# A decoder layer whose attention rows are loaded as 24 groups of 3 instead of 3 groups of 24

**Trace summary.** How to read it: one execution, slowest core, us unless ns; L and a number is a source line. 1 busy time by engine, 2 the same in 40 slices (tenths; PEclk the granted TensorE clock), 3 DMA queues, 4 the chain that set the end, 5 groups by cost and what they waited for, 6 DMA issues and landing times. The chain is left out here.

```text
span 515.8 us, 8903 instructions
## 1 busy us (share of the span) xinstructions
PE 320.4 (62%) x3096; PEld 216.5 (42%) x3096; DVE 315.8 (61%) x697; ACT 251.2 (49%) x466; POOL 178.3 (35%) x179
## 2 busy tenths in 40 slices
PE   0653573768387743732726678969999976931037
PEld 0322342555255531621515455636666654410037
DVE  7561652776466652331727648767988863688982
ACT  1334453675567530703537246545777764692230
POOL 7332635654665460622617102112711120122200
PEclk9975566778777776575857699999999997985559
DMA  7231341224122424130233113435434200000002
GB/s 248 80 89 79 105 110 78 81 98 119 79 80 97 117 88 115 52 104 26 64 93 91 23 47 80 112 79 144 116 90 101 52 3 0 0 0 0 0 1 81
DMA packets 49163, 38.94 MB, mean 76 GB/s; under 512 B 37312, under 2 KB 42304, under 8 KB 49120
## 3 DMA queue, kind: packets, MB, share of 16 engines
q1 hardware_dynamic: 49120, 38.39, 25.7%
HBM read 28.15 MB, written 10.22 MB: 74 GB/s over the span
## 5 line engine op out<-in xcount | busy, mean ns | idle before, releaser
L963 POOL TENSOR_TENSOR S_score<-S_score,S_recip 128x768 f32<-128x768 f32 x32 | 58.0, 1814 | 122.0 <-ACT S_recip L919 121.7
L809 PE MATMUL banks<-S_krows,S_qrows 78*128 78x128 bf16 x128 | 16.9, 274 | 62.3 <-DMA S_krows<-rows_self 38.8
L973 POOL TENSOR_SCALAR_AFFINE_SELECT S_score<-S_score 64x512 f32<-64x512 f32 x64 | 42.5, 664 | 6.9 <-POOL S_score L963 0.2
L1317 DVE TENSOR_REDUCE C_rowmax<-banks 128x4 f32<-128x512 f32 x64 | 43.9, 685 | 1.2 <-PE banks L1153 0.3
L1167 PE MATMUL banks<-early,S_recip 128*128 128x128 f32 x256 | 42.4, 289 | 1.5 <-ACT S_oT L934 1.3
L1239 ACT ACTIVATE C_probT<-banks 128x512 f32<-128x512 f32 x64 | 38.2, 597 | 8.0 <-PE banks L1167 6.8
L809 PEld LDWEIGHTS banks<-S_krows,S_qrows 78*128 78x128 bf16 x128 | 12.0, 124 | 67.6 <-DMA S_krows<-rows_self 40.8
L1231 ACT ACTIVATE S_recip<-banks,C_rowmax 128x128 f32<-128x128 f32 x64 | 23.7, 371 | 32.1 <-DVE S_recip L1326 32.0
L1025 DVE RECIPROCAL S_rden<-banks 128x16 f32<-128x16 f32 x16 | 4.1, 258 | 57.3 <-PE banks L872 57.3
L905 ACT ACTIVATE S_recip<-banks,eps_scaled 128x768 f32<-128x768 f32 x32 | 28.7, 898 | 20.0 <-PE banks L818 19.7
L872 PE MATMUL banks<-early,S_oT 128*128 128x128 f32 x32 | 8.2, 345 | 48.7 <-ACT S_oT L934 48.7
(11 more groups left out here) (170 smaller groups left out, 879.6 us busy)
## 6 DMA issues: line engine op xcount, KB each, us to landing
S_krows<-rows_self SPq DMA_DIRECT2D x32, 288.0 KB
S_qrows<-rows_self SPq DMA_DIRECT2D x16, 288.0 KB
S_qrows<-rows_cross SPq DMA_DIRECT2D x48, 96.0 KB
S_krows<-rows_cross SPq DMA_DIRECT2D x48, 96.0 KB
rows_self<-P_self_part SPq DMA_DIRECT2D x32, 128.0 KB, 2.6
rows_cross<-P_cross_part SPq DMA_DIRECT2D x32, 128.0 KB, 3.5
x_sb<-in_x SPq DMA_DIRECT2D x4, 256.0 KB, 6.2
context<-in_ctxT SPq DMA_DIRECT2D x4, 256.0 KB, 4.4
```

The source lines that it names most:

```text
L809: nc.tensor.matmul(p_s[:, A_LO, i, :, :], qrows[s][:, h, :], krows[s][:, :, h, 0:HALF], start=True, stop=True)
L963: pool.tensor_tensor(s, s, recip[:, n % 2, :, :, :], ALU.mult).then_inc(mul_done, 1)
L973: pool.affine_select(out=part, in_=part, compare_op=ALU.is_ge, fill=MASKED, base=0, pattern=[[0, 2 * PAIRS], [-1, HALF]], channel_multipli ...
L1317: dve.tensor_reduce(rowmax[n % 2][:, :], p_s[n % 2][:, :, :], AX.X, ALU.max).then_inc(max_done, 1)
```

**Old kernel.**

| what | value |
|---|---|
| time, median of 3 runs | 521.15 us (521.12 to 523.35) |
| profiled execution: its own time / its span | 517.85 us / 515.8 us |
| busy: PE / VectorE / ScalarE / GpSimd | 320.4 / 315.8 / 251.2 / 178.3 us |
| TensorE clock granted, mean | 0.778 |
| self loads: q x16 and k x32, each / norm rows x32, each | 288 KB / 24 KB |
| cross loads: q x48 and k x48, each | 96 KB |
| first score matmuls of self / of cross attention | 44.4 us / 286.3 us |
| first self load issued (L777) | 29.2 us |
| last score matmul of cross-attention | 414.8 us |
| ScalarE at L589 (high part of a cross projection) waiting for the store | 43.8 us in all, 4 times, longest 16.9 us |

**Task.**

```python
x = x + self_attention(layernorm(x))                 # rotary q and k, causal
x = x + cross_attention(layernorm(x), ctx, ctx)      # biases, band |i - j| <= 64
x = x + ffn(layernorm(x))                            # fake-quantised, width 384

# self-attention scores
dist2  = qn[:, None] + kn[None, :] - 2 * qk
scores = qk * qk / (dist2 + EPS) * scale
# cross-attention scores
scores = qk / sqrt(8)
```

**Patch.** The source of each stacked load is described as 24 rows (stride one row), each of 3 copies or parts, where it was 3 x 24. The same rows are loaded, and row 3d + r of the stack now holds what row 24r + d held, for q and k alike. Cross-attention's three loads of 24 rows for q and three for k become one of 72 rows each. The cross parts get a second set of buffers, taken in turn.

```diff
-            "cross": [sb(f"cross_part{p}", [128, 1, GT], bf16) for p in range(PARTS)]}
+            "cross": [[sb(f"cross_part{p}{s}", [128, 1, GT], bf16) for s in range(2)] for p in range(PARTS)]}
...
             n = cross_jobs.index((K, g))
-            if n:
-                other, before = cross_jobs[n - 1]
+            if n >= 2:
+                other, before = cross_jobs[n - 2]
                 eng.wait_ge(stored[other][before], all_stored[other])
+
+    def part_of(K, g, p):
+
+        return part["self"][p] if K == "self" else part["cross"][p][cross_jobs.index((K, g)) % 2]
...
# self-attention, load
-        sp.dma_start(qrows[s][0:PROD, :, :], bass.AP(rows.tensor, q.offset, [[0, PARTS], [line, QROWS], [1, line]])).then_inc(rows_in[s], 16)
+        sp.dma_start(qrows[s][0:PROD, :, :], bass.AP(rows.tensor, q.offset, [[line, QROWS], [0, PARTS], [1, line]])).then_inc(rows_in[s], 16)
         for copy in range(2):
             sp.dma_start(krows[s][0:PROD, copy, :, :],
-                         bass.AP(rows.tensor, k.offset, [[HD * line, PARTS], [line, QROWS], [1, line]])).then_inc(rows_in[s], 16)
+                         bass.AP(rows.tensor, k.offset, [[line, QROWS], [HD * line, PARTS], [1, line]])).then_inc(rows_in[s], 16)
...
# cross-attention, load
-    per_batch = 6 * 16
+    per_batch = 2 * 16
...
-        for r in range(PARTS):
-            q0 = r * QROWS
-            sp.dma_start(qrows[s][q0:q0 + QROWS, :, :], t["rows_cross"][b, 0, 0:QROWS, :, :]).then_inc(rows_in[s], 16)
-            sp.dma_start(krows[s][q0:q0 + QROWS, 0, :, :], t["rows_cross"][b, 1, r * HD:r * HD + QROWS, :, :]).then_inc(rows_in[s], 16)
+        rows, line = t["rows_cross"], H * S
+        q, k = rows[b, 0, 0:QROWS, :, :], rows[b, 1, 0:QROWS, :, :]
+        sp.dma_start(qrows[s][0:PROD, :, :], bass.AP(rows.tensor, q.offset, [[line, QROWS], [0, PARTS], [1, line]])).then_inc(rows_in[s], 16)
+        sp.dma_start(krows[s][0:PROD, 0, :, :], bass.AP(rows.tensor, k.offset, [[line, QROWS], [HD * line, PARTS], [1, line]])).then_inc(rows_in[s], 16)
```

More of the change, by code:

```diff
@@ L297, in project @@
     ways = {"self": 2, "ctx": 1, "xq": 1}
-    home = {"self": "self", "ctx": "cross", "xq": "cross"}
     cross_jobs = [(K, g) for K, g in JOBS if K != "self"]
@@ L385, in store @@
         def store(K, g):
-            rows, sides, parts = rows_of[K], sides_of[K], part[home[K]]
+            rows, sides = rows_of[K], sides_of[K]
             for p, done in enumerate((high_done, middle_done, low_done)):
@@ L389, in store @@
                     sp.wait_ge(done[K], ways[K] * g + n + 1)
-                    src = parts[p][:, n, :].rearrange("p (b s) -> p b s", b=GB)
+                    src = part_of(K, g, p)[:, n, :].rearrange("p (b s) -> p b s", b=GB)
                     for slot in (p, p + PARTS) if s == 1 and copied[p] else (p,):
@@ L470, in remainder @@
             dve.scalar_tensor_tensor(out=rest["cross"][:, :], in0=ps[:, SPARE_BANK, :], scalar=t["bk" if K == "ctx" else "bq"],
-                                     in1=part["cross"][0][:, 0, :], op0=ALU.add, op1=ALU.subtract).then_inc(rest_done[K], 1)
+                                     in1=part_of(K, g, 0)[:, 0, :], op0=ALU.add, op1=ALU.subtract).then_inc(rest_done[K], 1)
         def add_v(g):
@@ L570, in middle @@
             r = rest["self"][:, n, :] if K == "self" else rest["cross"][:, :]
-            act.activation(part[home[K]][1][:, n, :], r, ACT.Copy).then_inc(middle_done[K], 1)
+            act.activation(part_of(K, g, 1)[:, n, :], r, ACT.Copy).then_inc(middle_done[K], 1)
         def high_norms(g):
@@ L588, in high @@
                 act.wait_ge(q_ready[K], g + 1)
-                act.activation(part["cross"][0][:, 0, :], ps[:, SPARE_BANK, :], ACT.Identity, bias=t["bk" if K == "ctx" else "bq"]).then_inc(high_done[K], 1)
+                act.activation(part_of(K, g, 0)[:, 0, :], ps[:, SPARE_BANK, :], ACT.Identity, bias=t["bk" if K == "ctx" else "bq"]).then_inc(high_done[K], 1)
                 return
@@ L609, in low @@
             r = rest["self"][:, n, :] if K == "self" else rest["cross"][:, :]
-            pool.tensor_tensor(part[home[K]][2][:, n, :], r, part[home[K]][1][:, n, :], ALU.subtract).then_inc(low_done[K], 1)
+            pool.tensor_tensor(part_of(K, g, 2)[:, n, :], r, part_of(K, g, 1)[:, n, :], ALU.subtract).then_inc(low_done[K], 1)
         def bias_x(g):
```

**After the run.** New time over old: 0.848, so faster.

The changed kernel takes 442.24 us (median, 441.33 to 443.49) against 521.13 us: the ratio is 0.848, 95% interval 0.845 to 0.852. That is 79 us less.

A forecast was written before the change was run, and what follows sets the result against it. It took slow self loads, with ScalarE's store waits, to bound self-attention: 521 - 84 (self-attention) - 7 (first load) = 430 us, 8 times in 10 between 408 and 455.

The forecast's parts named there:

- the load was longer than the compute of a batch: Self-attention before: one load costs about 11.4 us, against 9.0 us for a batch of two unhindered units.
- it would hide at the rate of the cross loads: Self-attention: at 213 GB/s a load takes 4.3 us and hides in the 9 us of a batch.
- the first load would land about 7 us sooner: Start of self-attention: the first load takes 4.3 us where it took 11.4, saving about 7 us.
- cross-attention would not move: Cross stage: no gain expected, since its loads keep their shape, with two issues in place of six.
- The step that was mis-sized: Self-attention: 4.5 us a unit plus 0.2 us projection work, 4.7 x 32 = 150 us against 234: 84 us less.
- ScalarE and VectorE to become the limit: After the change these two engines would bound the kernel; no size given, the term known least.
- A reading that was wrong beside the sum: Self-attention before: TensorE idle 79.6 us before score matmuls for loads, another 25.7 and 23.2 us for ScalarE.
- The rival: Self loads: outer dimension not choosing engines, repeated row reads slow on one bank; 1 us more per load, 535 us; slower: 0.01.

**Why the kernel is faster, and where the prediction was right and wrong.**

**The main cause.** A self load before was a transfer with an outer dimension of 3, and it ran on three of the 16 DMA engines: with compute idle the DMA share was 0.20, at 80 GB/s. With an outer dimension of 24 the share is 0.74 to 0.78, twelve engines, at about 200 GB/s. A batch needs 912 KB, 11.7 us at the first rate, and the transfer can start only when its buffer has been read, and shares its engines with stores. A batch took 15.1 us (234.1 / 15.5) before and takes 10.8 us (167.1 / 15.5) now that the loads are hidden; with two sets of cross parts and the old loads it took 13.4, and TensorE waited for 12 of the 16 loads. With the shape of the self loads alone changed, the kernel took 460.2 us of 521.1, 61 of the 79 us: the slow load is the main cause. It is the shape of the transfer and not the order of the rows: with the rows in their old order, in transfers of 24, it took 458.2 us. With 17 + 7 outer rows in the new order it took 717.3 us, at a share of 0.06, one engine.

The idle time of TensorE's matmuls shows where the time of self-attention went. The page of the kernel before has

```profile
L809 PE MATMUL banks<-S_krows,S_qrows 78*128 78x128 bf16 x128 | 16.9, 274 | 62.3 <-DMA S_krows<-rows_self 38.8
L872 PE MATMUL banks<-early,S_oT 128*128 128x128 f32 x32 | 8.2, 345 | 48.7 <-ACT S_oT L934 48.7
```

The waits for loads fell from 38.8 to 3.8 us. Those for ScalarE fell from 23.2 to 5.3 us before the first scores of a unit and from 48.7 to 33.9 us at the matmuls that read `S_oT`. That is 35.0 and 32.7 us less, together about the 67.0 us by which self-attention got shorter. With the shape of the self loads alone changed these waits were 2.9, 11.0 and 41.5 us: all of the first part and 19.4 of the 32.7 us went with the loads, because ScalarE itself stood behind a store that they held up, as the second cause tells.

TensorE's granted clock over self-attention rose from 0.68 to 0.75 along with this, and its busy time there fell by 6.8 us. No run separates what that gave.

The Trainium skill, "DMA: Bandwidth & Descriptors", section "Why a DMA increments its semaphore by 16 and not by 1", states that a transfer of this kind, issued by SyncE, runs on the largest number of engines up to 16 that divides the outermost dimension of both sides, and on the lowest-numbered ones. By that, 3 rows against 72 give 3, 24 against 72 give 12, and 17 against 51 give 1. The traces agree: 0.20, 0.74 to 0.78 and 0.06 are 3, 12 and 1 of 16 within the reading. That they are the lowest-numbered engines no run here shows.

**The second cause.** ScalarE waited 43.8 us for the store of the last cross projection before. Two sets of buffers alone gave 488.6 us, 33 us less; on top of the new load shape they gave 18 us (460.2 to 442.2). Part of that wait was the loads' doing, since with the load shape alone it fell to 20.9 us. The longest wait in the kernel before shows how. SyncE issued a load at 221.20 to 224.22 us and the store from 224.27 us on; in the timeline ScalarE's next instruction is

```profile
237.73 0.69 ACT L589 ACTIVATE P_cross_part<-banks,late 128x512 bf16<-128x512 f32 x1 [16.88 <-DMA rows_cross<-P_cross_part]
```

and in the windows of that stretch (DMA share and GB/s stand last) the share is first that of load and store together, and then that of three engines:

```profile
228.00:230.00 2.00, 0.00 (x0) 0.00 (x0) 0.00 (x0) 0.00 (x0) 0.00 (x0) 0.50 0.64 180
230.00:232.00 2.00, 0.00 (x0) 0.00 (x0) 0.00 (x0) 0.00 (x0) 0.00 (x0) 0.50 0.20 80
```

The tail at 0.20 lasts until 237 us, and only then does ScalarE go on. I read this as the store's share on those three engines standing behind the load that uses only those; the trace names no engine, but the wait falling by half with the loads reshaped bears it out. From 226 to 237 us no compute engine was busy.

**Right.** That the load was longer than the compute of a batch, that it would hide at the rate of the cross loads, that the first load would land about 7 us sooner (the first scores came 8.0 us sooner, of which 1.0 is an earlier issue), and that cross-attention would not move (127.1 against 128.5 us; with the old cross loads put back the kernel took 439.9 us). With 14 of the 16 self loads left out the changed kernel took 443.5 us against 442.2: of those loads nothing is left on the path. But the margin was small: I set a load of 11.4 us against 9.0 us of compute, and a batch without load waits takes 10.8.

The total of 442.2 us against my 430 is one error partly covered by others. The stage gave 17 us less than I said, the first load 1 us more, and the profiled executions that I took the stage from differ by 74 us where the medians differ by 79.

**The step that was mis-sized.** I set a self unit at 4.5 us and 0.2 us for the projection work in between: 150 us for 32 units, against a window of 234 us before. The same window took 167.1 us, so self-attention gave 67 us where I had 84. The window holds 31 steps and not 32, so a step took 5.4 us, not 4.7. The 4.5 us came from one pair of units, and the 0.2 us from no row at all. By the starts of the score matmuls in the changed kernel's timeline, nine of the 31 steps took 3.1 to 4.5 us and the other 22 took 5.0 to 7.8; with 14 of the 16 loads left out the mean is the same 5.4. The lines of ScalarE in the changed kernel's self-attention show what the projections take there (busy time, mean ns | idle time before them and what ended it):

```profile
L592 ACT ACTIVATE P_cross_part<-banks,late 128x512 bf16<-128x512 f32 x4 | 2.7, 687 | 4.0 <-PE banks L521 4.0
L574 ACT ACTIVATE P_self_part<-P_rest_self 128x512 bf16<-128x512 f32 x4 | 2.5, 630 | 3.6 <-POOL P_rest_self L606 3.6
L595 ACT ACTIVATE P_self_part<-P_full 128x512 bf16<-128x512 f32 x4 | 2.5, 630 | 6.9 <-DVE P_full L454 6.9
...
L579 ACT ACTIVATE P_nhigh<-banks 128x512 bf16<-128x512 f32 x3 | 1.8, 590 | 3.3 <-PE banks L538 3.3
```

The nine groups of the projections' statistics and parts on ScalarE are busy for 18.4 us and wait for 19.4 us: 37.8 / 31 = 1.2 us a unit, six times my 0.2. With 4.5 us that would be 5.7, more than the 5.4 measured, so this is a reading of the size and not a sum that closes. That the projections' work and its in-order waits make the difference is argued from the rows; no run took them away. That it is not the loads is shown.

I also expected ScalarE and VectorE to become the limit. Neither was full: they were busy for 115.1 and 115.3 us of the 167.1, TensorE for 128.5. No engine bounds the stage by its busy time; which chain of waits between them does is open.

**A reading that was wrong beside the sum.** I wrote that TensorE sat idle for 79.6 us for loads, and another 25.7 and 23.2 us for ScalarE. The view adds the idle time of the matmul and of its weight load, which wait at the same time: 38.8 and 40.8 us are the two halves of 79.6, and 23.2 and 25.7 us are one wait seen twice. TensorE lost about half of what I told: its matmuls waited eight times for a load, not 16. The sum went by stages and did not use it.

**The rival.** That three copies of one row in succession would be slow, at 1 us for each of 16 loads, did not happen: the new shape alone took 460.2 us. (The 535 us given for it should have been 521 + 16 = 537.)

**What to carry to other kernels.**

Read a transfer's rate where nothing else runs: a DMA share that stood at 3/16 and at 1/16 gave away here that the transfer was on few engines. Then see which dimension comes first, on both sides; a reordered stack that two operands share costs no instruction. And ask whether short stores wait behind it: here reshaping the loads alone halved ScalarE's wait for 128-row stores, from 43.8 to 20.9 us.

A stage that is freed of its longest wait need not fall to the pace of one good pair of units (4.5 us here, where the mean came to 5.4); take the floor from the work of all engines that goes in between, waits in program order included.

**What the runs showed of the hardware.**

More outer rows can mean fewer engines: 17 outer rows against 51 partitions ran on one engine (share 0.06 to 0.07, 26 to 27 GB/s), where three outer rows against 72 ran on three (0.20, 80 GB/s). One engine's rate is the same in both: 80 / 3 = 27 GB/s.

Four times the engines did not give four times the rate: on twelve, the loads moved at 197 to 213 GB/s (self loads after, cross loads before), 16 to 18 GB/s an engine, with the share still at 0.74 to 0.78. Why an engine then moves at least a third less is not shown by any run.

Moving 14 of the 16 self loads, 912 KB each, beside compute costs compute nothing that can be measured (442.2 us with them, 443.5 us without), at a share of 0.46 over self-attention with them and 0.17 without.
